# The seam between two batches of a two-layer image kernel: statistics worked out inside the last pair, the table of outer taps in two parts on two queues, extremes by matmul

## What was changed

Five things are done at once.

1. The streamed images are measured on ScalarE instead of VectorE: an Identity pass and a Square pass over 128x512 with accumulated sums, and a copy of one column, in place of one bn_stats.
2. The statistics of the next batch are made inside the body of the last pair, and x of the next batch is loaded, padded and split there too. Scratch moves from pair_sum to x_stream, the maps' scratch to result, the small matmuls' output partly to ps_b.
3. The MLP, the taps and the shift are done around the last two gradients; all of the edge map and the blur weights come after them, at the head of the next batch.
4. The table of outer taps is written in two parts (channels 0 and 1, then 2 to 63), one tile's half on SyncE's queue and the other on ScalarE's: 72 DMAs instead of 36. SyncE waits for the second part before the first body.
5. The extremes are taken by a matmul with an identity, a reduction over two partitions, and a matmul with ones. GpSimd makes its first three pair sums ahead of the weights.

```diff
@@ sync
+        def write_beyond(eng, t, c0, c1, done):
+            for g, part in enumerate(stack_parts):
+                for e, row in enumerate(beyond_rows[t]):
...
+                    eng.dma_start(dst, src).then_inc(done, 16)
...
-            def enter(k, last_store):
-                for u in range(2):
-                    load_x(k * PAIRS, k, 0, u)
-                last_store()
-                for u in range(2):
-                    send_halo(k * PAIRS, u)
+            def enter(k):
                 write_table(k)
                 for u in range(2):
                     load_taps(k * PAIRS, u, u)
-                    fetch_halo(k * PAIRS, u)
-                write_beyond(k)
+                write_beyond(sp, 0, 0, 2, beyond_two[0])
+                for s in beyond_two:
+                    alone(sp.wait_ge(s, BEYOND * (k + 1)), "sp")
                 for u in range(2):
                     load_beyond_taps(k * PAIRS, u, u)
+                write_beyond(sp, 0, 2, C, beyond_rest[0])
...
             def batch(k, front, back, stream):
+                if back:
+                    if front:
+                        alone(sp.wait_ge(streamed, C * (k + 1)), "sp")
+                    for h in range(2):
+                        gather_seam(k - 1, h)
+                if front:
+                    enter(k)
                 if stream:
+                    alone(sp.wait_ge(xs, XS * (k + 1)), "sp")
...
                     for j in range(2):
                         load_stream(C + C * k + j, k + 1, j, j)
+                if front:
+                    for s in beyond_rest:
+                        alone(sp.wait_ge(s, BEYOND * (k + 1)), "sp")
@@ gpsimd
-                    pool.wait_ge(maps, MAPS * k)
-                    if front:
-                        alone(pool.wait_ge(xs, XS * (k + 1)), "pool")
-                    weighted_sums(k * C - C, 0, 0, first=True)
+                    pool.wait_ge(gathered, PAD * (C * (k - 1) + 1))
+                    for d in range(1, PAD + 1):
+                        pair_sums(k * C - C, 0, 0, d, first=True)
+                    alone(pool.wait_ge(maps, MAPS * k), "pool")
+                    for d in range(1, PAD + 1):
+                        weigh_sums(k * C - C, d)
...
-                if stream:
-                    enter(k + 1)
-                if front:
-                    alone(pool.wait_ge(maps, MAPS * k + 8), "pool")
-                    pool.partition_all_reduce(extreme_all[:, :], extreme[:, :], P, RMAX).then_inc(maps_all, 1)
...
             def x_power(k):
-                pool.wait_ge(xs, XS * k + 13)
-                pool.tensor_tensor(x_rstd, gvar, minus_half[:, :], ALU.pow).then_inc(xs_pow, 1)
+                pool.wait_ge(xs, XS * k + XS_COLS + 1)
+                pool.tensor_tensor(rstd_col, var_eps_col, minus_half[0:C, 0:1], ALU.pow).then_inc(xs_pow, 1)
@@ scalar
+            def row_sums(s, c, rows):
+                need(act, streamed, s)
+                nc.scalar.activation(junk[:, :, :], rows, ACT.Identity, scale=-1.0, bias=rows[:, 0, 0:1],
+                                     accum_out=x_stats[:, bass.ds(c, 1), 1]).then_inc(stream_sum, 1)
+                nc.scalar.activation(x_stats[:, bass.ds(c, 1), 0], rows[:, 0, 0:1], ACT.Copy).then_inc(stream_sum, 1)
+                alone(act.wait_ge(stream_sum, 2 * (s - C) + 2), "act")
+                nc.scalar.activation(junk[:, :, :], rows, ACT.Square, scale=-1.0, bias=rows[:, 0, 0:1],
+                                     accum_out=x_stats[:, bass.ds(c, 1), 2]).then_inc(streamed, 1)
...
                     if back:
                         copy_centre(b, i, 0)
+                    if stream:
+                        measure_stream(n, i, 0, 4 * n)
+                    if stream and not ahead:
+                        measure_stream(n, i, 1, 4 * n)
                     if front:
-                        sum_x1(n, i, 0)
+                        sum_x1(n, i, 0, seen + one)
                     if back:
                         round_blurred(b)
                     if front and behind:
                         square(m - 2, i - 1)
+                    if stream and ahead:
+                        measure_stream(n, i, 1, 4 * n + 1)
                     if back:
                         copy_centre(b + 1, i, 1)
...
+                if back:
+                    round_seam(k - 1)
+                    square_seam(k - 1)
                 if front:
+                    alone(act.wait_ge(table_in, 32 * (k + 1)), "act")
+                    write_beyond(act, 1, 0, 2, beyond_two[1])
+                if back:
+                    for d in range(1, PAD + 1):
+                        if d == 1:
+                            alone(act.wait_ge(maps, MAPS * (k - 1) + 18), "act")
+                        nc.scalar.activation(gauss[:, d], map_u, ACT.Exp, scale=-float(d * d)).then_inc(maps_exp, 1)
+                if front:
+                    write_beyond(act, 1, 2, C, beyond_rest[1])
                     alone(act.wait_ge(xs, XS * (k + 1)), "act")
@@ tensor
+            def extremes(k):
+                pe.wait_ge(maps, MAPS * k + 8)
+                nc.tensor.matmul(ps_small[0:2, 0:P], extreme[:, :], identity, start=True,
+                                 stop=True).then_inc(extreme_mm, 1)
+                pe.wait_ge(maps, MAPS * k + 10)
+                nc.tensor.matmul(ps_small[:, P:P + 2], ones[0:2, :], extreme_two[:, :], start=True,
+                                 stop=True).then_inc(extreme_mm, 1)
...
                     if front:
                         convolve(n, 0)
                         if behind:
                             sobel(m - 2, 0, n)
+                        if enter:
+                            x_means(k + 1, b if back else None)
                         convolve(n, 1)
+                    if enter:
+                        x_columns(k + 1)
@@ vector
             def batch(k, front, back, stream):
+                if back:
+                    split_seam(k - 1)
+                    add_edges(k * C - 1)
+                    weights_map(k - 1)
...
                     if back:
                         centre(b)
                         for d in range(1, PAD + 1):
                             add_pairs(b, d)
-                    if stream:
-                        measure_stream(n, i * 2, 0)
+                    if enter:
+                        row_means(k + 1, x)
...
                         add_edges(m - 2)
+                    if enter:
+                        group_stats(k + 1, x)
                     if back:
                         centre(b + 1)
                         add_pairs(b + 1, 1)
-                    if stream:
-                        measure_stream(n, i * 2 + 1, 1)
+                    if enter:
+                        columns(k + 1, x)
...
                         gather(b + 1, i, 1, 3)
+                    if enter:
+                        hidden_output(k + 1)
                     if front and behind:
                         add_edges(m - 1)
                 pairs(dve, k, body)
-                if stream:
-                    statistics(k + 1, XS * (k + 1))
                 if front:
                     add_edges((k + 1) * C - 2)
-                    add_edges((k + 1) * C - 1)
-                    split_seam(k)
                 if stream:
-                    enter(k + 1, XS * (k + 1))
-                if front:
-                    weights_map(k)
+                    scale_taps(k + 1, XS * (k + 1))
```

More of the change, by code:

```diff
@@ L127, in build @@
         table_in = sem("table_in")
-        beyond_in = [sem(f"beyond_in{j}") for j in range(4)]
+        beyond_two = [sem(f"beyond_two{t}") for t in range(HALVES)]
+        beyond_rest = [sem(f"beyond_rest{t}") for t in range(HALVES)]
         stored = [sem(f"stored{u}") for u in range(2)]
@@ L170, in build @@
         maps_exp = sem("maps_exp")
-        maps_all = sem("maps_all")
+        extreme_mm = sem("extreme_mm")
+        first_stats = sem("first_stats")
         edge_clear = sem("edge_clear")
-        held = {e: sem(f"held_{e}") for e in ("act", "dve", "pool", "sp")}
+        held = {e: sem(f"held_{e}") for e in ("act", "dve", "pool", "sp", "pe")}
         CHAIN, SCALES, HSTEPS = 5, 3, 4
-        XS, X_SCALED, XS_TAPS, XS_MM, XS_ACT, MAPS = 28, 21, 25, 6, 2, 23
+        XS, XS_COLS, XS_TAPS, XS_MM, XS_ACT, MAPS = 26, 13, 22, 5, 2, 25
         def need(eng, s, value):
@@ L228, in build @@
         spread = scratch[0:C, C:2 * C]
-        map_t = pair_sum[:, 1]
-        map_u = pair_sum[:, 2]
+        pooled_col, rstd_col, var_col, mean_col, kappa_col, var_eps_col = (small_v[0:C, j:j + 1]
+                                                                           for j in (3, 2, 4, 5, 6, 7))
+        map_t = result[:, 0]
+        map_u = result[:, 1]
+        seam_squares = result[:, :, :, :].rearrange("p d t w -> p (d t w)")
         edge = edges[:, 0]
@@ L366, in batch @@
                         load_stream(C + C * k + j, k + 1, j, j)
```

(190 more changed lines are left out.)

218 lines of the change are left out of this document (96 added, 122 removed).

## What the kernel has to compute

```python
# x: (16, 64, 256, 256) fp32
def gn(v):                                     # 32 groups of 2 channels
    g = v.reshape(B, 32, 2, H, W)
    return ((g - mean(g, (2,3,4))) / sqrt(var(g, (2,3,4)) + 1e-5)).reshape(v.shape)

def layer0(x):                                 # taps depend on the image
    pooled = mean(x, (2, 3))
    weights = sigmoid(gelu(pooled @ w1 + b1) @ w2 + b2).reshape(B*C, 1, 7, 7)
    return depthwise_conv(pad_reflect(x, 3), weights)

def layer1(x):                                 # 7x7 separable blur, width by edge strength
    edge = mean over channels of (sobel_x(x)**2 + sobel_y(x)**2)      # one map per batch
    edge = (edge - min(edge)) / (max(edge) + 1e-6)
    sigma = 0.6 + 0.6 * edge
    g = exp(-offs**2 / (2 * sigma**2)); g = g / sum(g)
    blur along W with g, then along H with g

x = x + layer0(gn(x))
x = x + layer1(gn(x))
```

## The kernel as it stood

| what | value |
|---|---|
| median of 3 runs | 13819.64 us |
| the profiled execution | 13835.04 us, span 13832.9 us |
| busy: TensorE, VectorE, ScalarE, GpSimd | 84%, 84%, 43%, 65% |
| in 2000 to 2100 us, mid-batch: TensorE, VectorE, ScalarE busy | 94.57, 95.93, 49.77 us of 100 |
| in 1740 to 1800 us, a seam: the same | 28.87, 24.65, 14.20 us of 60 |
| in 1800 to 1860 us, the same seam | 27.91, 36.06, 11.54 us of 60 |
| granted TensorE clock mid-batch, and in the two parts of the seam | 1.00; 0.66, 0.69 |

### Profiler output for the unedited kernel

One profiled execution on the slowest core, in us unless ns is written; L12 is line 12 of the kernel. 1 busy time (PEld: TensorE's weight loads), 2 busy tenths in 40 slices (PEclk: granted clock), 3 DMA queues, 4 the chain that ended last, 5 costly groups with the idle time before them and its releaser, 6 DMA issues.

```text
span 13832.9 us, 261615 instructions
## 1 busy us (share of the span) xinstructions
PE 11633.0 (84%) x55136; PEld 9571.3 (69%) x55136; DVE 11643.1 (84%) x18775; ACT 5884.0 (43%) x10913; POOL 9026.2 (65%) x9767
## 2 busy tenths in 40 slices
PE   4769979798997979889797998979799797979955
PEld 3657767676776767767676776767677676767744
DVE  3239979798997979889798998979899897989978
ACT  2334434344443444444443444444344344444411
POOL 1117767576775767667676776767577676757766
PEclk8879989899998989999898999989899898989966
DMA  6556666566665666566666666666666666665610
GB/s 178 151 143 184 184 167 186 163 184 168 186 184 164 187 167 184 158 188 185 167 184 167 186 169 179 183 169 186 165 184 181 170 184 168 183 167 159 163 30 29
DMA packets 3172525, 2311.13 MB, mean 167 GB/s; under 512 B 136784, under 2 KB 2911952, under 8 KB 3172304
## 3 DMA queue, kind: packets, MB, share of 16 engines
q1 hardware_dynamic: 3172432, 2310.29, 60.3%
HBM read 2010.04 MB, written 427.66 MB: 176 GB/s over the span
## 4 chain that ended last, share of the span: by engine, by line
PE 45%; DVE 19%; issue 12%; SPq 11%; DMA 5%; ACT 3%; POOL 2%; DVEq 1%; ACTq 0%; POOLq 0%
PE ps_conv L700 30%; PE ps_edge L687 9%; DVE ps_blur L838 4%; SPq L276 3%; DMA halo_rows<-x_parts 3%; DVE result L848 3%; ACT images L579 2%; DVE b_parts L827 2%; SPq L304 2%; PE ps_blur L675 2%; DVE y_parts L892 2%; DVE minus_var L873 2%; PE ps_conv L705 2%; DVE y_bias L887 2%; DMA halo<-halo_rows 1%
## 5 line engine op out<-in xcount | busy, mean ns | idle before, releaser
L700 PE MATMUL ps_conv<-x_parts,taps 128*128 128x512 f32 x21504 | 5373.2, 405 | 545.5 <-ACT images L579 458.6
L700 PEld LDWEIGHTS ps_conv<-x_parts,taps 128*128 128x128 f32 x21504 | 4107.0, 193 | 1619.4 <-issue 543.2
L423 POOL TENSOR_TENSOR pair_sum<-images 128x512 f32 (+1 forms) x3072 | 3211.6, 1060 | 1606.5 <-DVE ps_b L823 1183.6
L427 POOL TENSOR_TENSOR pair_sum<-pair_sum,gauss 128x512 f32<-128x512 f32 x3072 | 3943.4, 1292 | 42.7
L687 PE MATMUL ps_edge<-y_parts,band 128*128 128x512 f32 x10400 | 2788.1, 416 | 455.5 <-issue 224.1
L675 PE MATMUL ps_blur<-b_parts,band 128*128 128x512 f32 x6144 | 2524.5, 411 | 358.4 <-DVE b_parts L827 345.6
L687 PEld LDWEIGHTS ps_edge<-y_parts,band 128*128 128x128 f32 x10400 | 1971.3, 198 | 909.9 <-issue 435.7
L823 DVE TENSOR_TENSOR ps_b<-ps_b,pair_sum 128x512 f32<-128x512 f32 x3072 | 2136.1, 695 | 224.1 <-POOL pair_sum L427 149.8
L838 DVE TENSOR_TENSOR ps_blur<-ps_blur,gauss 128x512 f32<-128x512 f32 x3072 | 2072.7, 688 | 212.4 <-PE ps_blur L677 211.0
L542 ACT ACTIVATE junk<-ps_conv,shift 128x512 f32<-128x512 f32 x1024 | 706.2, 690 | 3206.2 <-PE ps_conv L705 3205.2
L676 PE MATMUL ps_blur<-b_parts,band 128*128 128x256 f32 x6144 | 1765.3, 287 | 0.0
(11 more groups left out here) (121 smaller groups left out, 10706.5 us busy)
## 6 DMA issues: line engine op xcount, KB each, us to landing
taps<-tap_table SPq DMA_DIRECT2D x1024, 896.0 KB, 7.6
x_raw<-in_x SPq DMA_DIRECT2D x1024, 256.0 KB, 3.5
out<-result SPq DMA_DIRECT2D x1024, 256.0 KB, 2.9
halo<-halo_rows SPq DMA_DIRECT2D x1024, 170.0 KB
tap_beyond<-tap_table SPq DMA_DIRECT2D x576, 224.0 KB, 5.0
taps<-tap_beyond SPq DMA_DIRECT2D x1024, 126.0 KB
x_stream<-in_x SPq DMA_DIRECT2D x496, 256.0 KB, 3.5
seam<-in_x SPq DMA_DIRECT2D x496, 256.0 KB, 5.5
```

The costliest lines, as they stand in the source:

```text
L423: pool.tensor_tensor(pair_sum[:, d - 1], slot(i, u, -d), slot(i, u, d), ALU.add).then_inc(sums, 1)
L427: pool.tensor_tensor(pair_sum[:, d - 1], pair_sum[:, d - 1], gauss[:, d], ALU.mult).then_inc(weighted, 1)
L700: nc.tensor.matmul(ps_conv[:, u], taps[:, u, tp * K + d], x_parts[:, u, xp, :, d:d + W], start=(j == 0 and d == 0), stop=False)
```

## Measured

The kernel now needs 16.5% more time.

The changed kernel takes 16098.41 us (16095.1 to 16118.05, 4 runs) beside 13815.3 us for the kernel before (13808.85 to 13833.31). The ratio is 1.1655, 95% interval 1.1638 to 1.1671: slower by a sixth. The forecast was 13580 us.

A forecast was written before the change was run, and what follows sets the result against it. It counted two places: the seam between batches, 15 times, and the 22.8 us pair, some 480 times. From 13820 us, less 310 at the seams, plus 70 in the pairs, it forecast 13580 us, range 13380 to 13780.

The forecast's parts named there:

- the table's bytes are not fewer: Between batches: the outer table moves as many bytes as before, and SyncE awaits it before loading the second pair, bounding the saving.
- The rival that it named for the other side: Measurements cost ScalarE more, each pair grows 0.9 us, +430 us, while batch changes bring 250: about 14000 us; slower 0.11.
- The seam: From a batch's last pair to the next batch's first, 15 times: 20 us saved each, 300 us, plus 10 in the final one.
- taps 25 us earlier: Between batches: the change writes the taps, which the outer table follows, about 25 us earlier.
- 3 us for the extremes instead of 8.84: Between batches, on the chain of the weights: the extremes take about 3 us in place of 8.84.
- sums ahead: Between batches: sums are made ahead; GpSimd's had begun at 1831.27 us. No separate size was given.
- ScalarE's 14 us of issues: Between batches, before ScalarE's first centre copy: 18 new DMA issues at 0.79 us each, 14 us.
- 5 us in the last pair: In each batch's last pair: about 5 us more, a cost set against the saving between batches.
- The pair: The 22.8 us repeated some 480 times: 0.15 us more each, +70 us in all.
- the wait that was to cap VectorE's gain: In each pair: VectorE already waits 0.27 us for the vertical matmul, so losing two bn_stats does not shorten the cycle.
- the measurement on ScalarE delays the copy: In each pair: the second measurement delays the centre copy some 1.3 us, which VectorE's freed bn_stats nearly absorb.
- 310 us of saving: Between batches: 15 x 20 = 300 us, plus 10 us after the last batch.

## Looking back

### Why the prediction was wrong

**The main cause.** The change parted the DMAs of the outer table from 64 channels into 2 and 62. A DMA whose outermost count was 64 used the work of all sixteen DMA engines (a share of 106%), one of 62 that of about two (14.4%). The second part of the table so took 172 us in each of 16 tables, where the whole table had taken 28.49 us on one queue, and SyncE and ScalarE, which issue it, could go on with nothing else: the stretch from the last pair to the first of the next batch grew from 105.4 to 242.5 us. With the number 2 replaced by 16 in the four calls (16 and 48 channels), and nothing else, the kernel took 13405 us instead of 16098 (on a chip where the kernel before is 79 us faster). With 3 (3 and 61 channels, 61 prime) it went up to 18890 us: the second part took 339.78 us and ran at 22 GB/s instead of 43. With the same parting put into the kernel before, that kernel went from 13736 to 16324 us. And with the whole table on one queue it stayed at 16194 us, so that the second queue is not needed for the loss.

**The step that failed.** The prediction said "the table's bytes are not fewer", and priced the new DMAs by the old ones: 18 on ScalarE's queue at 28.49/36 = 0.79 us, 14 us in all. They took about 10.2 us each. The bytes and packets were alike, 5.2 MB in some 10,000 packets in both traces; the rate was not, 43 GB/s beside 291. A duration was carried over from one shape to another, and the shape was what the rate hung on. The rival that it named for the other side, measurements so dear on ScalarE that each pair grows by 0.9 us, was not what happened: pairs were 22.82 us with the measurements on ScalarE and 22.79 without.

The Trainium skill has the rule, "DMA: Bandwidth & Descriptors", section "Why a DMA increments its semaphore by 16 and not by 1": the largest k up to 16 that divides the slowest dimension of both access patterns. It was not used, though it would have given two engines for 62. The runs agree with it at every count tried for the large part: 64 and 48 at 291 and 297 GB/s, 62 at 43, 61 at 22. Counts between, such as 60 or 56, were not tried.

**The seam without the cause.** Here the prediction was near, and by its own terms. It put 20 us saved a seam: taps 25 us earlier, 3 us for the extremes instead of 8.84, sums ahead, against ScalarE's 14 us of issues and 5 us in the last pair. With 16 and 48 channels the stretch from the last pair to the first fell from 105.4 to 79.9 us, and the last pair grew from 22.0 to 25.9 us, 21.6 us saved together; the two traces are from two chips. The table of taps was written 17.6 us after ScalarE's first write of y in the last pair, on average over the seams, instead of 43.3. ScalarE's issues held its centre copy by 14.74 us, of which VectorE waited 6.96. What the prediction left out there is smaller: ScalarE now also waits for the stream's load behind the table, and VectorE 7.67 us for ScalarE.

**The pair.** It put 0.15 us more for each, 70 us in all. There was next to none: the mean distance of pairs inside a batch was 22.82 us with the measurements on ScalarE (and 16 and 48 channels) and 22.79 us with them on VectorE (the kernel before with its DMAs parted into 2 and 62), on the same chip. VectorE was relieved, from 95.93 to 90.59 us busy of 100, and ScalarE loaded, from 49.77 to 64.22, and neither shows in the time; TensorE's 94.57 and 94.62 are alike. But the wait that was to cap VectorE's gain, 0.27 us a time for the vertical matmul, is not what took it up. In 100 us mid-batch VectorE waited 1.3 us for that matmul before and not at all after, and 7.8 us for ScalarE after (4.1 for centre copies, 3.7 for the rounded blur) where it had been 0.5. The part of the prediction that fits is the other one: the measurement on ScalarE delays the copy, and the time freed on VectorE absorbs it. No run moved the relief and the load apart.

**The sum.** 310 us of saving and 70 of cost were forecast. With 16 and 48 channels the kernel is 330 us faster than the one before on the same chip (13405.45 beside 13735.84 us, ratio 0.9754, interval 0.9738 to 0.977). The missing term was the narrow DMAs: 162.6 us in each of 15 seams (242.5 beside 79.9) and 162.9 us at the start (324.2 beside 161.3 to the first pair), 2602 of the 2693 us between 16098 and 13405 us. The two chips differ by another 79.

### What to carry to other kernels

When a DMA's range is parted, look at the outermost count of each part, not at its bytes: part so that each large part keeps a multiple of 16 (64 and 48 ran at 291 and 297 GB/s here), even if the first part then holds more than is needed at once (18 DMAs of 16 channels were issued in 14.67 us, 18 of two in 15.36). Engines that idle while the DMA share is low, 0.14 here, with a queue that issues for a long time, are the sign that a DMA runs on few engines. And a DMA issued from an engine that also computes costs that engine the whole time for which its queue is stuck: ScalarE stood 166.88 us. Moving the issues to another queue is no cure: with all of them on SyncE's, ScalarE waited 195.24 us for a load that stood behind them.

### What the runs showed of the hardware

- The rate by the outermost count of a DRAM to DRAM DMA in rows of 512 B: 291 GB/s at 64, 297 at 48 (two queues), 43 at 62, 22 at 61. From 62 to 61 it halves, and the busy share with it (14.4% to 7.2% of 16 engines). From 62 to 64 it grows by 6.8; by the count of engines, two to sixteen, it would be 8.
- One or two queues gave the same 43 GB/s for 62 channels (178.69 us for 36 DMAs on one, 172.07 us for 18 on each of two). The load of one raw image that comes next on SyncE's queue took 9.54 us to issue behind the DMAs of 62 channels on two queues, 4.47 us behind the same on one queue, 19.67 us behind those of 61 channels on two, and 0.39 us behind those of 48.
